# One norm for two and a new order of work in the projection stage of a two-layer transformer

## The edit

make_constants now loads chunk 0 of x only and waits for none; each chunk has its own semaphore, and the other three loads are issued in layer 0's project_qkv, chunk 1 behind gain and bias, chunks 2 and 3 behind the weights and ahead of the codes. VectorE waits for a chunk ahead of its norm. With affine, one set of statistics stands for both norms: its variance is multiplied by 1 + eps and eps² is added, xo is gone, and x1 is made from x. There are two xt buffers, and TensorE transposes chunk c + 1 between k and v of chunk c, in both layers. The loop is written out as four bodies on all engines.

```diff
--- before.py
+++ after.py
@@ -48,19 +48,20 @@
 
 
 
-def make_constants(nc, x_dram, x_sb, ident, ident_bf, mask_q):
+def load_x(sp, x_dram, x_sb, x_loaded, c):
+    sp.dma_start(x_sb[:, c * CT:(c + 1) * CT, :], x_dram[c].rearrange("(i p) d -> p i d", p=P)).then_inc(x_loaded[c], 16)
+
+
+def make_constants(nc, x_dram, x_sb, x_loaded, ident, ident_bf, mask_q):
 
     with ExitStack() as ctx:
         s = Scope(nc, ctx, "const")
-        x_loaded, filled, shaped = s.sem("x_loaded"), s.sem("filled"), s.sem("shaped")
+        filled, shaped = s.sem("filled"), s.sem("shaped")
         block = ctx.enter_context(nc.Block())
 
         @block.sync
         def _(sp):
-            for c in range(NCH):
-                sp.dma_start(x_sb[:, c * CT:(c + 1) * CT, :],
-                             x_dram[c].rearrange("(i p) d -> p i d", p=P)).then_inc(x_loaded, 16)
-            sp.wait_ge(x_loaded, 16 * NCH)
+            load_x(sp, x_dram, x_sb, x_loaded, 0)
 
         @block.gpsimd
         def _(pool):
@@ -87,10 +88,8 @@
 
 def chunks(eng, body):
 
-    body(0, True)
-    with eng.Fori(1, NCH - 1) as c:
-        body(c, True)
-    body(NCH - 1, False)
+    for c in range(NCH):
+        body(c, c + 1 < NCH)
 
 
 
@@ -99,8 +98,9 @@
 class NormStats:
 
 
-    def __init__(self, s, n=CT, tag=""):
+    def __init__(self, s, n=CT, tag="", twice=False):
         self.n = n
+        self.factor, self.term = (1.0 + LN_EPS, LN_EPS * LN_EPS) if twice else (1.0, LN_EPS)
         self.stats = s.sbuf(f"stats{tag}", [P, n, 6])
         self.mv = s.sbuf(f"mv{tag}", [P, n, 2])
         self.var = s.sbuf(f"var{tag}", [P, n])
@@ -126,7 +126,7 @@
         for i in range(self.n):
             dve.bn_aggr(self.mv[:, i, :], self.stats[:, i, :])
         dve.drain()
-        dve.tensor_scalar(self.var[:, :], self.mv[:, :, 1], LN_EPS, None, ALU.add)
+        dve.tensor_scalar(self.var[:, :], self.mv[:, :, 1], self.factor, self.term, ALU.mult, ALU.add)
         dve.drain()
         dve.reciprocal(self.inv[:, :], self.var[:, :]).then_inc(self.inv_done, 1)
 
@@ -155,7 +155,7 @@
 
 
 
-def project_qkv(nc, tag, x_sb, ident, w, affine, q_dram, k_dram, v_dram, heads, pitch, codes=None):
+def project_qkv(nc, tag, x_sb, ident, w, affine, q_dram, k_dram, v_dram, heads, pitch, codes=None, x_dram=None, x_loaded=None):
 
 
 
@@ -164,16 +164,14 @@
     hd = D // heads
     with ExitStack() as ctx:
         s = Scope(nc, ctx, tag)
-        ns = NormStats(s)
-        ns2 = NormStats(s, tag="2") if affine else None
+        ns = NormStats(s, twice=affine is not None)
         wt = [s.sbuf(f"w{n}", [P, KD, D]) for n in "qkv"]
         bqk = s.sbuf("bqk", [P, 2, KD])
         bv = s.sbuf("bv", [P, D])
-        xo = s.sbuf("xo", [P, CT, D]) if affine else None
         x1 = s.sbuf("x1", [P, CT, D]) if affine else None
         gb = s.sbuf("gb", [P, 2, D]) if affine else None
         xn = s.sbuf("xn", [P, CT, D])
-        xt = s.sbuf("xt", [P, KD, CHUNK])
+        xt = [s.sbuf(f"xt{z}", [P, KD, CHUNK]) for z in range(2)]
         hi = s.sbuf("hi", [P, 2, KD, CHUNK], F32R)
         lo = s.sbuf("lo", [P, 2, KD, CHUNK], F32R)
         vs = s.sbuf("vs", [P, CT, heads * pitch])
@@ -204,12 +202,17 @@
             if affine:
                 for j in range(2):
                     sp.dma_start(gb[:, j, :], affine[j].partition_broadcast(P)).then_inc(affine_loaded, 16)
+            if x_dram is not None:
+                load_x(sp, x_dram, x_sb, x_loaded, 1)
             for t, a in zip(wt, (w["Wq"], w["Wk"])):
                 sp.dma_start(t[:, :, :], a.rearrange("(k p) n -> p k n", p=P)).then_inc(qk_weights_loaded, 16)
             sp.dma_start(bqk[:, 0, :], w["bq"]).then_inc(qk_weights_loaded, 16)
             sp.dma_start(bqk[:, 1, :], w["bk"]).then_inc(qk_weights_loaded, 16)
             sp.dma_start(wt[2][:, :, :], w["Wv"].rearrange("(k p) n -> p k n", p=P)).then_inc(v_weights_loaded, 16)
             sp.dma_start(bv[:, :], w["bv"].partition_broadcast(P)).then_inc(v_weights_loaded, 16)
+            if x_dram is not None:
+                load_x(sp, x_dram, x_sb, x_loaded, 2)
+                load_x(sp, x_dram, x_sb, x_loaded, 3)
             if codes:
                 codes.load(sp)
 
@@ -238,22 +241,20 @@
         @block.vector
         def _(dve):
             def norm(c):
+                if x_dram is not None:
+                    dve.wait_ge(x_loaded[c], 16)
                 ns.on_vector(dve, lambda i: token_tile(x_sb, c * CT + i), c)
                 if affine:
+                    if c == 0:
+                        dve.wait_ge(affine_loaded, 32)
                     for i in range(CT):
-                        dve.tensor_scalar(xo[:, i, :], token_tile(x_sb, c * CT + i), ns.mean(i), ns.rstd[:, i:i + 1],
-                                          ALU.subtract, ALU.mult)
-                    dve.drain()
-                    ns2.on_vector(dve, lambda i: xo[:, i, :], c)
-                    wait(dve, affine_loaded, 32 if isinstance(c, int) and c == 0 else 0)
-                    for i in range(CT):
-                        dve.scalar_tensor_tensor(out=x1[:, i, :], in0=xo[:, i, :], scalar=ns2.mean(i), in1=gb[:, 0, :],
-                                                 op0=ALU.subtract, op1=ALU.mult)
+                        dve.scalar_tensor_tensor(out=x1[:, i, :], in0=token_tile(x_sb, c * CT + i), scalar=ns.mean(i),
+                                                 in1=gb[:, 0, :], op0=ALU.subtract, op1=ALU.mult)
                     dve.drain()
                 wait(dve, transposed, c)
                 for i in range(CT):
                     if affine:
-                        ins = dve.scalar_tensor_tensor(out=xn[:, i, :], in0=x1[:, i, :], scalar=ns2.rstd[:, i:i + 1],
+                        ins = dve.scalar_tensor_tensor(out=xn[:, i, :], in0=x1[:, i, :], scalar=ns.rstd[:, i:i + 1],
                                                        in1=gb[:, 1, :], op0=ALU.mult, op1=ALU.add)
                     else:
                         ins = dve.tensor_scalar(xn[:, i, :], token_tile(x_sb, c * CT + i), ns.mean(i),
@@ -287,13 +288,11 @@
         def _(act):
             def roots(c):
                 ns.on_scalar(act, c)
-                if affine:
-                    ns2.on_scalar(act, c)
 
             def copy_xt(c):
                 act.wait_ge(transposed, c + 1)
-                wait(act, v_done, c * 2)
-                act.activation(xt[:, :, :], ps_t[:, :, :], ACT.Copy).then_inc(xt_ready, 1)
+                wait(act, v_done, (c - 1) * 2)
+                act.activation(xt[c % 2][:, :, :], ps_t[:, :, :], ACT.Copy).then_inc(xt_ready, 1)
 
             def body(c, more):
                 if more:
@@ -328,18 +327,18 @@
                     j, m = n // KD, n % KD
                     wait(pe, lo_done, (c - 1) * NQ + n + 1)
                     for k in range(KD):
-                        ins = pe.matmul(ps_qk[:, n, :], wt[j][:, k, m * P:(m + 1) * P], xt[:, k, :],
+                        ins = pe.matmul(ps_qk[:, n, :], wt[j][:, k, m * P:(m + 1) * P], xt[c % 2][:, k, :],
                                         start=k == 0, stop=k == KD - 1)
                     ins.then_inc(qk_done, 1)
+                if more:
+                    turn(c + 1)
                 for b in range(2):
                     wait(pe, v_written, (c - 1) * 2 + b + 1)
                     for i in range(2):
                         for k in range(KD):
-                            ins = pe.matmul(ps_v[:, b, i, :], xt[:, k, (2 * b + i) * P:(2 * b + i + 1) * P],
+                            ins = pe.matmul(ps_v[:, b, i, :], xt[c % 2][:, k, (2 * b + i) * P:(2 * b + i + 1) * P],
                                             wt[2][:, k, :], start=k == 0, stop=k == KD - 1)
                     ins.then_inc(v_done, 1)
-                if more:
-                    turn(c + 1)
 
             turn(0)
             pe.wait_ge(qk_weights_loaded, 16 * 4)
@@ -2002,7 +2001,8 @@
         q_dram = nc.dram_tensor("q_parts", [2, D, T], F32, kind="Internal").ap()
         k_dram = nc.dram_tensor("k_parts", [2, D, T], F32, kind="Internal").ap()
         first_sem = nc.free_semaphores[0]
-        make_constants(nc, a["L0_attn_X"], x_sb, ident, ident_bf, mask_q)
+        x_loaded = [s.sem(f"x_loaded{c}") for c in range(NCH)]
+        make_constants(nc, a["L0_attn_X"], x_sb, x_loaded, ident, ident_bf, mask_q)
 
         w0, w1 = ({n: a[f"L{layer}_attn_{n}"] for n in ("Wq", "bq", "Wk", "bk", "Wv", "bv", "Wo", "bo")}
                   for layer in (0, 1))
@@ -2012,7 +2012,8 @@
         with ExitStack() as mlp_ctx:
             s0 = Scope(nc, mlp_ctx, "dense")
             codes = Codes(s0, a["codes"])
-            project_qkv(nc, "qkv0", x_sb, ident, w0, affine, q_dram, k_dram, v0, 16, 32, codes)
+            project_qkv(nc, "qkv0", x_sb, ident, w0, affine, q_dram, k_dram, v0, 16, 32, codes,
+                            a["L0_attn_X"], x_loaded)
             decoder = Decoder(s0, codes, a["scales"])
```

## The program it belongs to

```python
def _layernorm(x, axis=-1, eps=1e-05):
    m = jnp.mean(x, axis=axis, keepdims=True)
    v = jnp.var(x, axis=axis, keepdims=True)
    return (x - m) / jnp.sqrt(v + eps)
...
mu = jnp.mean(X, axis=-1, keepdims=True)
var = jnp.mean(jnp.square(X - mu), axis=-1, keepdims=True)
Xn = (X - mu) * jax.lax.rsqrt(var + EPS) * ln_g + ln_b
Q = split_heads(Xn @ Wq + bq)
K = split_heads(Xn @ Wk + bk)
V = split_heads(Xn @ Wv + bv)
...
x = x + _L0_attn_ref(_layernorm(x, axis=-1), ln_g, ln_b, Wq, bq, ...)
```

## Where the time went without the edit

| | |
|---|---|
| runs | 1477.61, 1477.82, 1478.6 us; median 1477.82 |
| profiled execution | 1485.07 us |
| its span, first to last instruction | 1483.2 us |
| mean granted TensorE clock | 0.937 of full speed |
| TensorE, VectorE, ScalarE, GpSimd busy | 86%, 54%, 29%, 34% |
| DMA | 210.35 MB, mean 142 GB/s |
| layer 0's projection stage, with the load of x | 0 to 88.7 us |
| layer 1's projection stage | 641.97 to 705.97 us |

### Its profile

One profiled execution on the slowest core, in us unless ns is written; L12 is line 12 of the kernel. 1 busy time (PEld: TensorE's weight loads), 2 busy tenths in 40 slices (PEclk: granted clock), 3 DMA queues, 4 the chain that ended last, 5 costly groups with the idle time before them and its releaser, 6 DMA issues. The chain is left out here.

```text
span 1483.2 us, 22490 instructions
## 1 busy us (share of the span) xinstructions
PE 1268.3 (86%) x6348; PEld 888.1 (60%) x6348; DVE 806.5 (54%) x2185; ACT 431.8 (29%) x847; POOL 502.1 (34%) x602
## 2 busy tenths in 40 slices
PE   3859998987899999978799979748999999999950
PEld 2435555655688888845455565446777676676740
DVE  6747877743544343355445437984545444454437
ACT  1204544554533333222234422101222222222210
POOL 0042332333300000000400000867777777677720
PEclk9968989999999999989799989879999999999985
DMA  5598854800000000025543101019999999999949
GB/s 176 215 210 130 122 82 73 115 9 29 29 1 1 1 0 1 1 96 210 153 113 104 46 32 61 3 47 295 298 300 292 286 285 283 275 286 279 252 142 339
DMA packets 129927, 210.35 MB, mean 142 GB/s; under 512 B 26807, under 2 KB 59563, under 8 KB 129848
## 3 DMA queue, kind: packets, MB, share of 16 engines
q1 hardware_dynamic: 101911, 162.02, 40.8%
q0 software_dynamic: 15264, 34.78, 8.0%
q10 hardware_dynamic: 12672, 12.58, 2.4%
HBM read 168.92 MB, written 48.30 MB: 146 GB/s over the span
## 5 line engine op out<-in xcount | busy, mean ns | idle before, releaser
L1786 PE MATMUL experts_ps_gu<-experts_wgu,experts_xt 128*128 128x352 f32 x636 | 223.0, 473 | 13.7 <-DMA experts_wgu<-L_ffn_w_gate_up 6.3
L912 DVE TENSOR_REDUCE att_mx<-att_ps 128x1 f32<-128x512 f32 (+3 forms) x240 | 151.6, 652 | 87.1 <-PE att_ps L713 52.8
L713 PE MATMUL att_ps<-att_ks,att_qs 96*128 96x512 f32 (+4 forms) x384 | 157.2, 477 | 40.2 <-DMA att_ks<-k_parts 27.4
L1913 POOL DMA_INDIRECT y_parts<-experts_y,moe_target x159 | 161.5, 1015 | 69.2 <-DVE experts_picked L1877 34.9
L1907 POOL DMA_INDIRECT experts_x<-x_rows,moe_source x159 | 157.1, 988 | 62.8 <-issue 51.8
L1829 ACT ACTIVATE experts_xt<-experts_ps_x 128x256 f32<-128x256 f32 x159 | 60.9, 383 | 362.1 <-PE experts_ps_x L1775 362.1
L1807 PE MATMUL experts_ps_y<-experts_wd,experts_ht 96*128 96x256 f32 x636 | 163.4, 379 | 0.0
L1786 PEld LDWEIGHTS experts_ps_gu<-experts_wgu,experts_xt 128*128 128x128 f32 x636 | 111.7, 190 | 85.7 <-ACT experts_xt L1829 33.2
L849 ACT ACTIVATE att_pt<-att_ps 128x1024 f32<-128x1024 f32 (+3 forms) x160 | 121.7, 763 | 135.8 <-PE att_ps L735 135.4
L1860 DVE COPY experts_ht<-experts_ps_h 96x256 f32<-96x256 f32 x159 | 66.9, 421 | 149.5 <-PE experts_ps_h L1796 149.5
L713 PEld LDWEIGHTS att_ps<-att_ks,att_qs 96*128 96x128 f32 (+1 forms) x384 | 80.3, 214 | 92.7 <-issue 55.1
(11 more groups left out here) (217 smaller groups left out, 2265.6 us busy)
## 6 DMA issues: line engine op xcount, KB each, us to landing
experts_wgu<-L_ffn_w_gate_up SPq DMA_DIRECT2D x159, 352.0 KB, 8.7
experts_wd<-L_ffn_w_down SPq DMA_DIRECT2D x159, 176.0 KB
att_qs<-q_parts SPq DMA_DIRECT2D x112, 128.0 KB, 3.4
att_ks<-k_parts SPq DMA_DIRECT2D x112, 128.0 KB, 5.3
combine_got<-y_parts ACTq DMA_DIRECT2D x24, 512.0 KB, 8.8
q_parts<-qkv_hi SPq DMA_DIRECT2D x8, 512.0 KB, 2.9
q_parts<-qkv_lo SPq DMA_DIRECT2D x8, 512.0 KB, 3.7
k_parts<-qkv_hi SPq DMA_DIRECT2D x8, 512.0 KB, 3.4
```

The source lines that it names most:

```text
L713: ins = pe.matmul(out, qs[a][z][0:rows_a, h, i * P:(i + 1) * P], ks[a][z][0:rows_a, h, 0:width(i)], start=a == 0, stop=a == last_part and ...
L912: dve.tensor_reduce(mx[:, hs[0]:hs[-1] + 1, i], ps_1[:, (u.n * ng + g) % 2, 0:len(hs) * width(i)] .rearrange("p (h w) -> p h w", h=len(hs) ...
L1786: ins = pe.matmul(ps_gu[:, u.bank, 0:2 * FE], xt[:, u.bank, k, :], wgu[u.slot][:, k, :], start=k == 0, stop=k == KD - 1)
L1913: pool.indirect_dma_start(out=parts_dram[:, :], out_offset=bass.IndirectOffsetOnAxis(ap=target[:, n:n + 1], axis=0), in_=y[n % L][:, :], i ...
```

## A guess before measuring

It took VectorE to set layer 0's pace, after 9.8 us nearly idle, and TensorE layer 1's; 17.5 us from layer 0 plus 3.6 from layer 1, 21.1 off 1477.8, gave 1456.7 us, range 1450.5 to 1463.5.

## Measured

New time over old: 0.9876, so faster.

| | before | changed |
|---|---|---|
| median of six runs (us) | 1477.71 | 1457.01 |
| lowest and highest of them | 1473.96 to 1481.5 | 1453.05 to 1467.64 |
| ratio, with its 95% interval | | 0.9876 [0.9848, 0.9905] |
| profiled execution (us) | 1485.07 | 1455.07 |
| its span | 1483.2 | 1453.2 |

The forecast was 1456.7 us, in a range of 1450.5 to 1463.5. The change takes 20.7 us off the medians. The ratio is the one on record and needn't be the quotient of the medians: its centre stands for 18.3 us, and its interval reaches from 14.0 to 22.5 us.

What follows compares the result with a forecast made beforehand.

Steps and rivals of the forecast that it cites:

- Start: Layer 0's start: VectorE's first stats at 5.0 instead of 9.81 us, 4.8 us earlier, the load order costing nothing.
- One norm: Layer 0's norm on VectorE: 5.04 us gone, 7.05 left; the first norm runs from 5.0 to 12.1 us.
- Order and pace of layer 0: Layer 0's chunks: 12.3 us each instead of 15.8, a 0.9 us wait for xn replacing 1.2 for xt.
- End of the stage: Layer 0's last stores: q's of chunk 3 at 61.0 us, attention's first load at 71.2; stage gain 17.5 us.
- Layer 1: Layer 1's projection stage: the hole before q goes three times, 3.6 us gained, bounds nothing and 3.8.
- Unrolling: Four bodies in place of the loop, both layers: zero, plus or minus 0.5 us.
- The sum: Both projection stages: 17.5 + 3.6 = 21.1 us off 1477.8, giving 1456.7 us.
- A: Layer 0's start isn't gained, as instructions or g, b and weights come late; 1465 us, chance 0.08.
- B: Layer 1 gives nothing, as values moved behind the transposes push v's store and the end; 1460.3 us, chance 0.06.
- D: More is gained, by a better clock phase at attention's start or faster stores; 24 to 27 us, 1452, chance 0.04.
- C: Slower: the wait for xn drops TensorE's clock in every chunk of layer 0; 1487 us, chance 0.04.

Runs made afterwards that it cites:

- f1: The changed kernel with g and b awaited on a semaphore each, x1 waiting for g and xn for b; one run, 1456.13 us.
- f2: The changed kernel with layer 0's transposes between v's halves, q's and k's stores awaited apart, and g and b awaited apart; median 1449.68 us.
- a1: The changed kernel with two norms in a row again in layer 0, all else as changed; median 1472.53 us.
- e0: The changed kernel itself, unedited, run and profiled a second time; median 1459.47 us, ratio 0.9868 to the kernel before.
- a3: The changed kernel with one xt buffer and the transposes behind v again, in both layers; median 1464.17 us.
- c1: The changed kernel with x1 written twice in each norm of layer 0, output unchanged; one run, 1460.12 us.
- c2: The changed kernel with layer 0's transposes of the next chunk between the two halves of v; median 1456.88 us.
- c3: The changed kernel with layer 0's transposes between v's halves, plus stores of q and of k awaited apart in layer 0; median 1454.42 us.
- b4: The kernel before the change with its loop written out as four bodies, nothing else; median 1478.92 us, ratio 0.9998.

## Review

### Why the prediction was right, step by step

*Start: right.* Stats 4.77 (5.0 forecast), first transposes 11.85 (12.1), q of chunk 0 at 15.09 (15.3), k's end at 25.02 (25.2). Two assumptions in it were poorer than this agreement. The prediction allowed 1 us at most, should g be late, and named nothing for b, for which x1 waits as well. In seven of eleven profiles of the changed kernel and its variants x1 waited 1.5 to 2.0 us for it; of the other four, two had the wait moved (f1, f2), and one had it hidden under the second norm (a1). It is the term of this step that was mis-sized. And the weights, with their forecast landing at about 10 us, had less cover: the last of them, bv, issued at 6.78, landed 6.8 us later, at 13.6, so 1.5 us ahead of q, not 4 (stats of chunk 1, at 13.70, waited for it; f1's row names it, 2.4 us, and nothing was behind that). The step that failed in both is the rate: 350 GB/s is that of rows 3, with nothing but 512 KB loads of x, and at 5 to 7 us it was 86 to 145 (e0). The late b cost the stage 0.5 us (e0 against the first profile) to 1.1 (e0 against f1), the weights nothing. The order's loads are fourteen, not thirteen; no number rests on that. Chunk 0 landed 3.9 us behind its issue at 0.81 (4.1 taken). The estimate from the Trainium skill (DMA: Bandwidth & Descriptors, Latency and other measured facts) gave 3.5; the row decides, by 0.4 us.

*One norm: right.* First stats to transposes 7.08 (7.05). a1 shows that this is the part on which the rest hangs in layer 0: without it the stage is 19.0 us longer. What the shorter norm would give alone, in the old kernel, was not run.

*Order and pace of layer 0: right.* 12.25 us a chunk (12.3), waits for xn of 0.84 and 0.83 (0.9), none for xt, v of chunk 3 at 60.71 (61.05). a3 finds the value of the order, 1.6 to 2.1 us, c1 and c2 the price of the wait from both sides: what it is longer or shorter is what the chunk is.

*End of the stage: right.* The landing of chunk 2's stores was 57.78, by ScalarE's release (58.8 forecast), q's store 60.01 (61.0), and from there 10.32 us to the attention's first load, the same as before (10.32). 70.33 against 71.2: 0.7 of the 0.9 is the stores' landing, 5.7 us behind the last lo instead of 6.4, and most of the rest is that lo, done at 52.04 instead of 52.4. That the stores and not v end the stage is borne out by c2 and c3.

*Layer 1: mechanism right, size too small.* 3.6 us were forecast and 5.1 measured, beyond the upper bound of 3.8. The step that failed is the worth of a hole, taken from its bracket. The period fell by 1.5 us, not by the 1.2 of the bracket. The bracket is only TensorE's idle time; from the transposes to the next q it was 2.24 us in the kernel before (the row below to 665.64 of rows 6), from the transposes to v it is 0.88 now (640.35 to 641.23), and the q that came behind a hole took 3.70 instead of 3.60. That makes 3 x 1.5 = 4.5; the remaining 0.6 is the first q, 5.72 against 6.39 us, in part at a granted clock of 0.50 in both, and differs by execution. Over ten profiles with the new order the stage took 58.9 to 59.8 us, over three without it 63.5 to 64.0.

```profile
663.40 1.04 PE L322 MATMUL qkv_ps_t<-all_ident,qkv_xn 128*128 128x128 f32 x8
```

*Unrolling: right.* Some 0.3 to 0.5 us a stage (b4), where 0 plus or minus 0.5 was forecast; one pair of profiles can't tell more.

*The sum.* The stages gave 23.5 us in the first pair of profiles, and 17.9 + 5.1 = 23.0 with e0's; forecast were 21.1. The medians gave 20.7 and 20.4. So the total agrees better than its parts, and that is luck: some 2 us too little in the stages, and 2 to 3 us that the runs didn't show. Those are within the intervals (e0's ratio reaches from 14.9 to 24.1 us), and whether another stage took them back can't be told.

*The rivals.* A fell with the first stats at 4.77 and q of chunk 0 at 15.09, not 20; a small part of it, b, came true in most executions. B fell with layer 1's stage, and b4 and a3 say that it is the order. D didn't happen as it was told, 24 us or more: attention 0 with the dense block took 552.69 against 553.26 us, and of its other half, stores that land faster, 0.7 us came true. C fell by the changed kernel's rows and by c1, and its price was wrong as well. It took "some 30 us" for three chunks at the slow clock throughout, but in a1, where the clock does fall in two chunks, it is back within some 6 us, and a fall costs 2.1 to 2.7 us (2.8 in b4's q, 6.48 instead of 3.70 us). By an estimate from these rows three such falls would have cost 6 to 9 us, and the change would still have been faster. On the rule of the Trainium skill (TensorE: Matmul & The Clock Gate, HAM oscillation — how this bites in real kernels) that waits between bursts can send the engine back to the slow clock in every round, the trace of a1 agrees, in both rounds with 5.87 us of wait, and that of c1 shows none of it at 2.57 us.

### What to carry to other kernels

In an in-order pipeline, compare the lengths first: moving a step ahead of independent work pays only if its input is ready by then, and costs more than before if it isn't (a1 against a3). Read the gain of a removed hole from the distance between the starts of the steps around it, not from the idle bracket alone, which left out a fifth here (1.2 of 1.5 us). When a stage's start gets shorter, look again at every small load that the old length hid, and take its landing time from several executions: the one profile at hand may be the lucky one.
